# Cross attention with 32-query score rows in four key quarters, f32 scores in 16 array tiles, and VectorE turning the probabilities

**Profile.** The page is one execution under the profiler, slowest core; times in us unless marked ns, Lnnn a source line. Parts: engine busy times, 40 slices in busy tenths (PEclk is TensorE's granted clock), DMA queues, the critical chain, the costliest instruction groups (busy, mean ns, idle before and its releaser), DMA issues.

```text
span 383.1 us, 8928 instructions; the slowest of 8 cores (378.2 to 383.1 us)
## 1 busy us (share of the span) xinstructions
PE 359.2 (94%) x3416; PEld 316.6 (83%) x3416; DVE 268.7 (70%) x695; ACT 226.8 (59%) x560; POOL 79.3 (21%) x129
## 2 busy tenths in 40 slices
PE   1999898999979999999998999999999999999997
PEld 0899567987769887699876887788889999999996
DVE  5736895767857678775878766557625879998871
ACT  3632686527785367863575746664844697666560
POOL 3350266202480222812124010100000000000000
PEclk9988999999999999999999999999999999999999
DMA  6947696431643305524059033600603966654000
GB/s 185 322 180 261 253 270 227 166 122 65 193 175 131 130 3 197 233 87 173 3 219 373 8 105 118 226 3 0 217 8 116 317 220 217 219 193 148 1 3 27
DMA packets 25818, 58.54 MB, mean 153 GB/s; under 512 B 4144, under 2 KB 16560, under 8 KB 25648
## 3 DMA queue, kind: packets, MB, share of 16 engines
q1 hardware_dynamic: 25072, 57.57, 43.6%
q10 hardware_dynamic: 704, 0.40, 0.4%
HBM read 38.01 MB, written 0.26 MB: 100 GB/s over the span
## 4 chain that ended last, share of the span: by engine, by line
PE 75%; SPq 7%; DMA 7%; DVE 4%; issue 3%; ACT 2%; POOL 0%; ACTq 0%; DVEq 0%; POOLq 0%
PE bank L364 17%; PE bank L1450 10%; PE bank L1411 10%; PE bank L415 8%; DMA stack<-KT_low 6%; SPq L266 6%; PE bank L435 5%; PE bank L908 5%; PE bank L973 4%; PE bank L401 3%; PE bank L389 2%; PE bank L1393 2%; PE bank L935 2%; SPq L255 2%; PE bank L1433 2%
## 5 line engine op out<-in xcount | busy, mean ns | idle before, releaser
L666 DVE CUSTOM_DVE_ANT_0 probs<-bank,bias 128x400 f32<-128x400 f32 (+2 forms) x128 | 70.8, 570 | 28.5 <-PE bank L401 27.1
L572 ACT ACTIVATE probs<-probs,neg_max 128x802 f32<-128x802 f32 x64 | 61.7, 965 | 23.4 <-DVE neg_max L671 23.3
L415 PE MATMUL bank<-ident,probs 128*128 128x128 f32 (+1 forms) x416 | 65.8, 280 | 2.5 <-ACT probs L572 2.5
L415 PEld LDWEIGHTS bank<-ident,probs 128*128 128x128 f32 (+1 forms) x416 | 46.7, 140 | 14.3 <-issue 7.7
L401 PE MATMUL bank<-stack,QS 128*128 128x400 f32 (+1 forms) x128 | 45.3, 389 | 4.0 <-DVE top L666 3.3
L540 ACT COPY PT<-bank 128x512 f32<-128x512 f32 x64 | 33.6, 525 | 23.5 <-PE bank L415 22.9
L435 PE MATMUL bank<-PT,V 128*32 128x128 f32 (+1 forms) x832 | 37.8, 280 | 2.5 <-ACT PT L540 2.5
L540 DVE COPY PT<-bank 128x512 f32<-128x512 f32 x48 | 32.9, 686 | 7.0 <-PE bank L415 6.9
L324 POOL TENSOR_TENSOR QS<-queries,pairmask 128x128 fp32r<-128x128 f32 x32 | 14.4, 472 | 108.6 <-PE bank L401 107.9
L435 PEld LDWEIGHTS bank<-PT,V 128*32 128x32 f32 (+1 forms) x832 | 20.3, 108 | 17.3 <-issue 12.3
L1491 ACT ACTIVATE h_raw<-bank,b 128x256 f32<-128x256 f32 x56 | 25.3, 541 | 15.4 <-PE bank L1411 15.4
(11 more groups left out here) (150 smaller groups left out, 856.7 us busy)
## 6 DMA issues: line engine op xcount, KB each, us to landing
raw_w<-in_w SPq DMA_DIRECT2D x16, 1024.0 KB, 7.0
stack<-KT_high SPq DMA_DIRECT2D x64, 200.2 KB, 2.4
stack<-KT_low SPq DMA_DIRECT2D x32, 200.2 KB, 2.4
bias<-in_bias SPq DMA_DIRECT2D x8, 800.5 KB, 10.8
raw_c<-in_ctxT SPq DMA_DIRECT2D x8, 401.0 KB, 6.4
raw_c<-in_ctxT SPq DMA_DIRECT2D x8, 400.0 KB, 7.6
a_wo<-in_a_wo SPq DMA_DIRECT2D x1, 2048.0 KB, 10.5
a_wq<-in_a_wq SPq DMA_DIRECT2D x1, 1536.0 KB, 8.9
```

Source lines behind the costliest of these rows:

```text
L415: last = nc.tensor.transpose(turn_bank[r][0:n, (t % 2) * D + i * P:(t % 2) * D + (i + 1) * P], probs[a % 2][:, i, t * P:t * P + n], ident[ ...
L572: nc.scalar.activation(probs[r][:, i, at:to], probs[r][:, i, at:to], ACT.Exp, bias=neg_max[r][:, i:i + 1], accum_out=total[r][:, i, half:h ...
L666: nc.vector.tensor_tensor_reduce(probs[r][:, i, at:at + n], score_bank[m % 2][:, 0:n], bias[:, 2 * a + i, at:at + n], 1.0, LOWEST, ALU.add ...
```

**Timings so far.**

- measured, median of 3 runs: 382.89 us (382.58 to 383.19)
- profiled execution: 384.87 us, span of its slowest core 383.1 us
- busy: PE 94%, PEld 83%, DVE 70%, ACT 59%, POOL 21%
- chain that ended last: PE 75%, SPq 7%, DMA 7%, DVE 4%, issue 3%, ACT 2%
- 50 us from 100 us on: PE, PEld, DVE, ACT, POOL busy: 47.00, 39.40, 35.63, 31.31, 17.56 us

**Computes.**

```python
x = x + xattn(layernorm(x), ctx_1024, bias)     # x (32, 64, 256), ctx (32, 1601, 256), bias (1, 16, 64, 1601)
x = x + gated_attention(layernorm(x))
x = x + experts(layernorm(x))

def xattn(inputs_q, inputs_kv, bias):           # 16 heads of 16
    q = einsum('bld,dhk->blhk', inputs_q, wq) + bq
    k = einsum('bld,dhk->blhk', inputs_kv, wk) + bk
    v = einsum('bld,dhk->blhk', inputs_kv, wv) + bv
    logits = einsum('bqhd,bkhd->bhqk', q / sqrt(16), k) + bias
    attn = softmax(logits, axis=-1)
    return einsum('bqhd,hdf->bqf', einsum('bhqk,bkhd->bqhd', attn, v), wo) + bo
```

**Patch.** A unit becomes four rounds of a chunk (four head pairs). A round has 32 queries of one head of each of the four pairs, and its 128 rows are four quarters of the keys times 32 queries. Each of the four PSUM banks takes one pair's scores, 416 columns, from four matmuls of 32 x 32 tiles in plain f32, so the high and low parts of queries and keys and the stack are gone. The largest value of a query lies over four groups of rows, so it is taken by a TensorE turn, a VectorE reduction and a matmul that spreads it. VectorE turns the probabilities in SBUF in blocks of 32 x 32. ScalarE keeps both the keys and the values; GpSimd takes part of the high parts of the context. The weighing is done for a whole chunk of four rounds, in two parts.

```diff
-COLS = [(0, 402), (402, 400), (802, 400), (1202, 400)]
+COLS = [(0, 384), (384, 384), (768, 418), (1186, 416)]
+NR, QR, QS_PARTS = 4, 32, 4
+GROUPS = 2 * LQ // QR
+ROUNDS = KC * GROUPS
+NCHUNK, NROUND = B * KC, B * ROUNDS
@@ tensor
-        def piece(b, a, m):
-            ...
-            nc.tensor.matmul(score_bank[m % 2][:, 0:n], QS[u % 2][:, i, :, :], stack[:, u % 2, i, at:at + n],
-                             start=True, stop=True).then_inc(s_filled, 1)
-        def turn(b, a, f):
-            ...
-                    last = nc.tensor.transpose(turn_bank[r][0:n, (t % 2) * D + i * P:(t % 2) * D + (i + 1) * P],
-                                               probs[a % 2][:, i, t * P:t * P + n], ident[:, :])
+        def score(R):
+            ...
+                pe.wait_ge(s_read, NR * R)
+            ...
+            for r in range(NR):
+                rows = slice(r * PR, (r + 1) * PR)
+                for a in range(QS_PARTS):
+                    last = nc.tensor.matmul(score_bank[r][a * QR:(a + 1) * QR, 0:ST * QR], QM[rows, c, b, h2, at:at + QR],
+                                            keys_of(n)[rows, :, a, :], start=True, stop=True)
+                last.then_inc(s_filled, 1)
+        def turn_tops(R):
+            pe.wait_ge(s_read, NR * (R + 1))
+            ...
+            nc.tensor.matmul(small_bank[0:NR, tops_at], top[R % 2][:, :], ident[:, :], start=True, stop=True).then_inc(tops_turned, 1)
+        def spread_tops(R):
+            pe.wait_ge(neg_ready, R + 1)
+            for a in range(QS_PARTS):
+                last = nc.tensor.matmul(small_bank[a * QR:(a + 1) * QR, spread_at[R % 2]], neg_row[R % 2][0:NR, :],
+                                        ident[0:NR, 0:NR], start=True, stop=True)
+            last.then_inc(neg_spread, 1)
+        def weigh(n, part):
+            ...
+                pe.wait_ge(turned, 2 * GROUPS * (n + 1))
+            ...
+            for t in SUM_TILES[part]:
+                rows = rows_of(t)
+                for r in range(NR):
+                    last = nc.tensor.matmul(out_bank[r * PR:(r + 1) * PR, 0:P], V[b % 2][0:rows, t, (NR * c + r) * PR:(NR * c + r + 1) * PR],
+                                            turned_for(n, rows, r, t), start=(t == 0), stop=(t == ST - 1))
+        def step(R):
+            n, g = divmod(R, GROUPS)
+            turn_tops(R)
+            if R + 1 < NROUND:
+                score(R + 1)
+            spread_tops(R)
+            if g == 3 and n:
+                fold_heads(n - 1)
+            ...
+            for event in events_at(R):
+                project(*event)
+            if g in (1, 2) and n:
+                weigh(n - 1, g - 1)
@@ scalar
-            nc.scalar.activation(probs[r][:, i, at:to], probs[r][:, i, at:to], ACT.Exp, bias=neg_max[r][:, i:i + 1],
-                                 accum_out=total[r][:, i, half:half + 1]).then_inc(exp_done, 1)
+        def keep_spread(R):
+            act.wait_ge(neg_spread, R + 1)
+            nc.scalar.copy(neg_max[R % 2][:, :], small_bank[:, spread_at[R % 2]]).then_inc(neg_kept, 1)
+            ...
+        def exponential(R, r):
+            nc.scalar.activation(probs[R % 2][:, r, :], probs[R % 2][:, r, :], ACT.Exp, bias=neg_max[R % 2][:, r:r + 1],
+                                 accum_out=total[:, R % TOTALS, r:r + 1]).then_inc(exp_done, 1)
+        def step(R):
+            ...
+            keep_spread(R)
+            for r in range(NR // 2):
+                exponential(R, r)
+            for event in todo[:1]:
+                keep_projected(*event)
+            ...
+            for r in range(NR // 2, NR):
+                exponential(R, r)
+            for event in todo[1:]:
+                keep_projected(*event)
@@ vector
+        def logits(R, r):
+            ...
+                dve.wait_ge(turned, 2 * (R - 1))
+            dve.wait_ge(s_filled, NR * R + r + 1)
+            nc.vector.tensor_tensor_reduce(probs[R % 2][:, r, :], score_bank[r][:, 0:ST * QR], bias[:, R % ROUNDS, r, :], 1.0, LOWEST,
+                                           ALU.add, ALU.max, top[R % 2][:, r:r + 1]).then_inc(s_read, 1)
+        def largest(R):
+            dve.wait_ge(tops_turned, R + 1)
+            ...
+            nc.vector.tensor_reduce(neg_row[R % 2][0:NR, :], small_bank[0:NR, tops_at].rearrange("p (a q) -> p q a", a=QS_PARTS),
+                                    AX.X, ALU.max, negate=True).then_inc(neg_ready, 1)
+        def turn(R, half):
+            ...
+            for r in range(half * NR // 2, (half + 1) * NR // 2):
+                dve.wait_ge(exp_done, NR * R + r + 1)
+                last = nc.vector.transpose(PT[:, slot_of(R) // 2, slot_of(R) % 2, r, :], probs[R % 2][:, r, :])
+            last.then_inc(turned, 1)
+        def step(R):
+            n, g = divmod(R, GROUPS)
+            for r in range(NR):
+                logits(R, r)
+            if R:
+                turn(R - 1, 0)
+            largest(R)
+            if R:
+                turn(R - 1, 1)
+            ...
```

**Estimate beforehand.** The prediction took VectorE to bound the cross attention rounds: 5.2 us plus half a microsecond of waits, 5.7 us a round. With -10 us there and -4 us at the start, 382.9 became 369 us, range 354 to 386.

**After the run.** New time over old: 0.934, so faster.

The changed kernel takes 358.15 us against 383.04 us for the kernel before in the same runs, a ratio of 0.934 (95% interval 0.931 to 0.937). Executions in which cores ran at a lower granted clock throughout are left out of such comparisons; where the profiled execution of an experiment had such cores (clock near 0.91), the text names the cores at 0.97 or more that it reads.

The account below looks back on a forecast made before the run.

Parts of the forecast that it names:

- the kernel before was bound by TensorE: Cross attention scores before the change: TensorE sets the pace, 6.0 us a set, its turns of the probabilities 1.9 us.
- TensorE no longer binds, VectorE does: Cross attention rounds after the change: TensorE needs about 4.1 us a round, VectorE 5.2 us and so sets the pace.
- TensorE's round: TensorE's time per cross attention round after the change: 6.0 - 1.9 - 1.5 + 1.5 = 4.1 us.
- VectorE's round: VectorE per cross attention round: reads 2.7 us, turns 2.2 us, largest value and small work 0.35 us; 5.2 us.
- half a microsecond of waits: Added to each cross attention round for three engines near each other and the maximum's path; 5.7 us a round, 182 us.
- The scores on 16 tiles: Score matmuls of a round: 32 records at 46 ns, 1.5 us, if all 16 tiles stream at once.
- The rival: Score matmuls stream only four tiles at a time: round 6.5 us, kernel about 395 us; slower in all had chance 0.20.
- The start: Before the first scores: only one half of the keys and no stack are needed, about 4 us earlier.
- The end: After the last read: the last chunk's weighing after its turns gives nothing more.

**Why the prediction was right in sign and range and short in size.**

- The main cause of the gain is TensorE's smaller work between the first and the last scores. Four score reads took 6.0 us before and take 5.0 us after the change, 32 us over the 32 rounds, and TensorE is idle for about as long in both (9.8 and 11.4 us). The largest item that went is its transposes of the probabilities, 40.6 us. Putting 392 transposes of 128 x 128 back on TensorE in the changed kernel cost 41.9 us (400.05 against 358.15 us), which is their whole time at 0.109 us each and more than the whole gain of 24.9 us. That the kernel before was bound by TensorE, and that its transposes were the large item, was forecast rightly.
- The step "TensorE no longer binds, VectorE does" was wrong. Leaving a third of the products out of the projections of three batches, 16.6 us of TensorE's work, took 8.2 us off the changed kernel; leaving out half of VectorE's transposes, 1.0 us in each of 26 rounds, took off only 3.4 us. TensorE paces the rounds still, at 5.0 us. VectorE lies just under it: with TensorE lightened, a round was 4.5 us and VectorE was busy for 96% of the time. Only in the last rounds, which have no projections, does VectorE pace (20.2 of 21 us busy).
- The term behind that step is TensorE's round, 4.1 us in the sum and 5.0 us on the chip. The sum was the 6.0 us of before without the transposes, with the scores left at 1.5 us. It took 1.9 us for the transposes, by the time that their records cover; from start to start they were 1.3 us a set. It had nothing for transposing and spreading the largest value of each query, which take 0.6 us a round, nor for the projections of the first batch that now lie behind the first score, 0.3 us. Scores and weighing gave back 0.5 us more than forecast (1.1 to 0.8 and 0.9 to 0.7 us), which hid a part of this.
- VectorE's round was mis-sized too, 5.2 us in the sum and at most 4.5 us on the chip, and with it the round as a whole, which was VectorE's 5.2 us and half a microsecond of waits: 5.7 us forecast and 5.0 measured (22 us over 32 rounds). I added up the lengths in the records: 0.67 us for a score read with its accumulator. The reads start 0.51 us apart, and this could be seen before the change too, where reads 570 ns long start 0.49 us apart. The Trainium skill, Perfetto Trace Analysis, section Optimizing Scalar/DVE Operations, says of the fixed overhead that a profiled latency is about twice the engine-busy part, "since the write-acknowledgement half overlaps with the next instruction". By that rule the step is shorter than the record, and the trace agrees: 0.51 against 0.59 + 0.08 us.
- The scores on 16 tiles were forecast at 1.5 us a round, and their records cover 1.0. The rival, that the tiles stream four at a time, is what one sees when the same matmuls are confined to four tiles: 3.0 us a round, and 430.93 us for the kernel. The tile layout is a second condition of the gain, beside the transposes.
- The start was undersized: 4 us earlier forecast, 10.6 us measured. In the kernel before, the first score stands behind half of the keys, all eight query projections and five of the first batch's seven value projections, 8.0 us of TensorE's chain; in the changed kernel only behind half of the keys and two query projections of whole chunks.
- The end was forecast at zero and gave back 14.3 us. The last read comes at 181 us, but the last heads follow 22.2 us later (16.1 before) and the rest takes 151.6 us (143.4 before). TensorE was idle for 5.9 of the last 21 us of the rounds, in which VectorE paced, while the gated attention's projections stood in the order behind them, and the granted clock was at 0.84 there and 0.61 from 210 to 215 us. This is read from the trace; no run moved these projections forward.
- Errors of 22 us in the rounds and 7 us at the start, both on the side of too slow, were partly cancelled by these 14 us. The rest is 15 us between the two profiled executions and 11 us between the forecast of 369 us and the measured 358.15 us. That the time fell in the range of 354 to 386 us is in part luck: without what the end gave back it would have been about 344 us.
- How the parts join is only partly settled. In the kernel before, leaving out 19 of 26 transposes a unit, 33 us of TensorE by the distance of their starts, brought 14.5 us on the two cores whose clock stayed up best. Dropping the DMAs that stack the keys brought nothing alone (381.6 against 382.0 us) and no more than 2 us with fewer transposes, and shortening the PSUM copies brought 1 to 5 us more. The changed kernel weighs values in long groups (48 records in 1.5 us) where the one before has groups of 16 records of 0.8 us, 32 against 46 ns a record. That the other half of the transposes' time lies in such short groups is argued from this and was not tried.

**What to carry to other kernels.**

When work is moved between two engines that are both near the pace of a loop, size each engine's loop by the distance between starts of its instructions in the timeline, not by the sum of their lengths or the time that they cover; by cover a transpose was 0.16 us and by starts 0.109 us, and VectorE's round came out 0.7 us too long. Count the small steps that the new form adds on the engine that is to be relieved; here they were 0.6 us of a 5.0 us round. Load added to the engine that paces cost its full time here, and load taken off it gave about half, until another engine's reads had to be waited for; so test in both directions. When a stage gets shorter, look at what the next stage had hidden under it: part of that comes out at the end.

**What the runs showed of the hardware.**

- f32 matmuls of 32 rows by 32 columns and 416 wide, two records each: 32 records are 1.0 us long on 16 tiles and 3.0 us on the four tiles of one row group; the next matmul starts 0.72 and 2.82 us behind the first record.
- TensorE's transposes of 128 x 128 f32 have records of 0.28 us and start 0.109 us apart; 392 of them in the changed kernel cost 41.9 us.
- VectorE transposes 128 x 416 f32 in blocks of 32 x 32 from SBUF to SBUF in 580 ns, two in a row in 1.08 to 1.10 us. The Trainium skill, VectorE: DVE Perf Modes, section The three transpose paths, says that VectorE's path gives 32 x 32 blocks only; the changed kernel's layout of four key quarters by 32 queries fits that.
- A chain of waits can run for 37% of its length in a window over DMAs whose removal changes nothing (381.6 against 382.0 us), when the engine beside them is nearly always busy.
- With 19 of 26 transposes a unit left out of the kernel before, the four cores with the highest clock had a mean of 0.971 to 0.986, where all eight cores of the kernel before had 0.995 or more in the same runs.
